# Layer 0's gated product moved from GpSimd to VectorE

**Trace summary.** How to read it: one execution, slowest core, us unless ns; L and a number is a source line. 1 busy time by engine, 2 the same in 40 slices (tenths; PEclk the granted TensorE clock), 3 DMA queues, 4 the chain that set the end, 5 groups by cost and what they waited for, 6 DMA issues and landing times. The chain is left out here.

```text
span 1241.1 us, 17686 instructions
## 1 busy us (share of the span) xinstructions
PE 1009.1 (81%) x5184; PEld 790.7 (64%) x5185; DVE 811.6 (65%) x1852; ACT 545.5 (44%) x775; POOL 529.1 (43%) x497
## 2 busy tenths in 40 slices
PE   2688898979898897989556778678647999999996
PEld 2566676758676675767323344445436889999996
DVE  3547687776868787675458888889742444554554
ACT  2544445453544445344146455554214344444441
POOL 2152626263352626245027758889830222222222
PEclk9888998988879898999667888888667999999999
DMA  6100000000000000000080000000025611111110
GB/s 230 23 1 14 1 15 1 6 10 0 14 0 14 1 11 3 4 10 1 0 277 0 1 0 18 17 17 18 32 71 188 215 58 37 34 34 41 33 34 5
DMA packets 31012, 46.16 MB, mean 37 GB/s; under 512 B 4653, under 2 KB 24750, under 8 KB 30704
## 3 DMA queue, kind: packets, MB, share of 16 engines
q1 hardware_dynamic: 21360, 31.47, 8.6%
q0 software_dynamic: 3408, 8.43, 1.8%
q10 hardware_dynamic: 6192, 5.68, 1.8%
HBM read 34.38 MB, written 11.05 MB: 37 GB/s over the span
## 5 line engine op out<-in xcount | busy, mean ns | idle before, releaser
L933 PE MATMUL l_bank<-l_split 128*128 128x512 f32 (+1 forms) x624 | 151.9, 388 | 10.0 <-DVE l_split L789 7.0
L2063 PE MATMUL moe_hidden<-l_buffers,xres 128*128 128x128 f32 x1248 | 148.7, 279 | 0.6 <-ACT xres L1994 0.6
L2063 PEld LDWEIGHTS moe_hidden<-l_buffers,xres 128*128 128x128 f32 x1248 | 145.4, 195 | 1.1 <-ACT xres L1994 1.0
L2072 PE MATMUL moe_out<-l_buffers 128*128 x624 | 141.0, 380 | 0.0
L933 PEld LDWEIGHTS l_bank<-l_split 128*128 128x128 f32 x624 | 112.4, 209 | 39.9 <-issue 16.2
L2072 PEld LDWEIGHTS moe_out<-l_buffers 128*128 128x128 f32 x624 | 115.8, 191 | 14.0
L742 DVE SCALAR_TENSOR_TENSOR l_buffers<-l_bank,l_buffers 128x511 f32<-128x511 f32 (+2 forms) x120 | 89.0, 748 | 37.3 <-ACT l_buffers L577 34.5
L1762 PE MATMUL l_bank<-l_buffers 128*128 128x512 f32 x192 | 102.1, 683 | 11.5 <-issue 6.2
L2000 ACT ACTIVATE l_buffers<-l_buffers 128x1024 f32<-128x1024 f32 x39 | 41.2, 1057 | 158.8 <-DVE l_buffers L2018 158.8
L1964 POOL TENSOR_TENSOR l_buffers<-l_buffers 128x1 f32<-128x1 f32 x39 | 22.2, 568 | 186.8 <-DVE l_buffers L2034 186.8
L1046 PE MATMUL l_bank<-l_buffers 128*128 128x256 f32 x256 | 76.5, 450 | 18.6 <-ACT l_buffers L624 14.9
(11 more groups left out here) (263 smaller groups left out, 2196.0 us busy)
## 6 DMA issues: line engine op xcount, KB each, us to landing
l_buffers<-in_w SPq DMA_DIRECT2D x16, 1024.0 KB, 6.0
l_buffers<-slots ACTq DMA_DIRECT2D x39, 129.0 KB, 2.2
xres<-in_x SPq DMA_DIRECT2D x1, 3584.0 KB, 17.4
l_buffers<-in_w_in SPq DMA_DIRECT2D x1, 1160.0 KB, 8.3
l_buffers<-in_tables SPq DMA_DIRECT2D x1, 1032.0 KB, 6.4
l_buffers<-l_buffers SPq DMA_DIRECT2D x8, 128.0 KB, 2.2
l_split<-l_own_hi SPq DMA_DIRECT2D x8, 128.0 KB
l_split<-l_own_lo SPq DMA_DIRECT2D x8, 128.0 KB
```

The source lines that it names most:

```text
L933: ins = mm(ps, a, b, start=(i == 0), stop=(i + 1 == len(pairs)))
L2063: ins = mm(hidden_t[s.par][:, f * P:(f + 1) * P], w1_now[:, s.par, k * FF + f * P:k * FF + (f + 1) * P], x_t[:, s.par, k], start=(k == 0), ...
L2072: ins = mm(outs[s.par][:, 0:D], h_t[:, s.par, f], weights[:, bass.ds(e * EXPERT_COLS + (KD * FF + f * D), D)], start=(f == 0), stop=(f == ...
```

**Timings so far.**

| what | before |
|---|---|
| median of 3 runs | 1250.79 us |
| lowest and highest | 1249.31, 1253.79 us |
| the profiled execution's own time | 1242.94 us |
| its span in the profile | 1241.1 us |
| mean granted TensorE clock | 0.888 |
| busy in the span: TensorE, VectorE | 1009.1 us (81%), 811.6 us (65%) |
| busy in the span: ScalarE, GpSimd | 545.5 us (44%), 529.1 us (43%) |
| from 60 to 560 us: TensorE, VectorE | 434.31 us, 361.26 us busy |
| from 60 to 560 us: ScalarE, GpSimd | 238.25 us, 217.12 us busy |
| L506, the product on GpSimd | 32 times, 62.2 us, 66.8 to 587.2 us in the span |

**Task.**

```python
z = zxbcdt[..., :D_INNER]
...
y = _ssd(xs * dt[..., None], dt * A, Bm, Cm)
y = y + D_skip[None, None, :, None] * xs
y = y.reshape(b, l, D_INNER)
yg = y * jax.nn.silu(z)
yg = yg * jax.lax.rsqrt(jnp.mean(jnp.square(yg), -1, keepdims=True) + RMS_EPS) * norm_w
return x + yg @ out_proj_w.T
```

**Change tried.** The product of y and the gate is issued by VectorE in `chunk(j)`, after the evacuation of the state and before the multiply of the next chunk's mix. ScalarE's sum of squares waits for its own last use of the same scratch tile.

```diff
             def gated(j):
                 if j:
                     inverse_rms(j - 1)
-                ssd.taken(pool, s, f"y{j}")
-                ssd.taken(pool, s, f"z{j}")
-                nc.gpsimd.tensor_tensor(yg[:, j % 2], y[:, j % 2], z[:, j % 2], ALU.mult).then_inc(yg_ready.sem, 1)
...
             def square_of(j):
                 act.wait_ge(yg_ready.sem, yg_ready.upto(s, j + 1))
+                if j or not first(s, 0):
+                    act.wait_ge(ms_ready.sem, ms_ready.upto(s, j))
                 nc.scalar.activation(square, yg[:, j % 2], ACT.Square, scale=float(INNER) ** -0.5,
...
                     ssd.drain(ins, f"state{j}")
-                    multiply(s, j + 1)
                 else:
                     y_chain.end()
+                ssd.taken(dve, s, f"y{j}")
+                ssd.taken(dve, s, f"z{j}")
+                nc.vector.tensor_tensor(yg[:, j % 2], y[:, j % 2], z[:, j % 2], ALU.mult).then_inc(yg_ready.sem, 1)
+                if j + 1 < TILES:
+                    multiply(s, j + 1)
                 if j:
                     residual(j - 1)
```

**Estimate beforehand.** TensorE was taken to set layer 0's pace, its longest stop being the normalisation. Some 3 us more in chunk 0, about zero in chunk 2, less 1.3 us direct wait gave plus 1.7 us: 1252.5 us, range 1244 to 1260.

**Outcome.** New time over old: 1.0075, so slower.

The changed kernel takes 1259.07 us, the median of 17 runs, against 1249.40 us for the kernel before in as many runs beside it: a ratio of 1.0075, 95% interval 1.0056 to 1.0094. The medians lie 9.7 us apart, and the interval stands for 7 to 12 us. A ratio leaves out the executions that are more than 1.5% above the quickest of the same kernel.

The account below looks back on a forecast made before the run.

Parts of the forecast that it names:

- the case that had been given 3 chances in 10: Whole kernel: the outcome slower than the kernel before, beyond the band of within 0.3%; chance 0.30.
- the slower rival: Layer 0: the product's 0.65 us delays both waited-for chains in full, in 7 or 8 sequences; 1260 us; slower given 0.30.
- the sum: Layer 0: some 3 us more in chunk 0, about zero in chunk 2, less 1.3 us direct wait; about plus 1.7 us.
- GpSimd's queue does not run dry: Chunk 0: next multiplies move up, so the four normalisation pieces still meet four GpSimd operations; running dry would give 1242 us.
- plus 0.4 us in each of 7 sequences: Chunk 0: the product holds GpSimd's L464 back 0.65 us, a shorter operation in line saves about 0.25; some 3 us.
- its 0.7 us wait in chunk 2: Chunk 2: VectorE's tiny L766 saves 0.7 us, the new product costs 0.65 on the same chain; about zero.
- The direct wait of 1.3 us: Layer 0: TensorE's stop for the product itself, 1.3 us, goes away.
- two chains: Layer 0: the chains to TensorE's waits for the normalisation (chunk 0) and the dt series (chunk 2), each delayed 0.65 us.

**Why the prediction was right in its range and wrong in its middle.**

It forecast 1252.5 us, within 0.3% of the kernel before as the likeliest, and a range of 1244 to 1260 us. The time came out at 1259.07 us: inside the range with under 1 us to spare, in the case that had been given 3 chances in 10. The range held by the width that the slower rival gave it, and not by the sum.

**The main cause.** In chunk 0 of each sequence the product stands on VectorE ahead of the normalisation of the next sequence, for which TensorE stands still. It delays that normalisation, and TensorE's wait for it grew from 18.9 us to 31.6 us. With one such product merely added in that place and all else left as before, the kernel took 12 us more (1260.12 against 1248.09 us). With chunk 0's product alone moved it took 12 us more as well. With only the products of the other chunks moved, the ratio was 0.9993 (0.9963 to 1.0023), nothing clear of the noise. And with chunk 0's product on VectorE but behind the normalisation, the kernel took 1234.88 us.

**The place was right.** The prediction named TensorE's longest stop in layer 0, the wait for the normalisation, as the place where the change acts, and named the GpSimd queue beside it. That is right as a mechanism: the product holds up that normalisation, and GpSimd's queue does not run dry under it.

**The step that failed was its size:** plus 0.4 us in each of 7 sequences, 3 us in all. The normalisation is four pieces of 256 columns on VectorE; ahead of it stand the copy of the state, now the product, and the multiply of the next chunk's mix. From the end of that copy to TensorE's transposes of the normalised rows, the traces show plus 10.8 us in sum (37.6 to 48.4 us), of which 4.3 us belong to one sequence that had happened to pass quickly in the profile before. The six others grew by 6.5 us, 1.1 us each. Against the kernel with only the other chunks moved, which has no such quick sequence (40.3 us), it is plus 8.1 us. The estimate assumed two regularities that don't hold once the pieces start later:
- that the delay is the product's 0.65 us. It was 0.6 us in five sequences, but 1.5 us and 1.85 us in two, where the product took 1.04 and 1.07 us instead of 0.67 us beside GpSimd's operations and the multiply behind it 2.06 us instead of 1.21 us.
- that each of the four pieces gets its turn after one GpSimd operation. In four sequences it was so, 4.27 us for the four, even shorter than the usual 4.5 us. In three a single piece waited 4.12 to 4.19 us, through GpSimd operations one behind another.

**The clock was not in the sum, and its part stays open.** The prediction counted only wait time. In the profile after, the eight transposes behind the wait take 1.74 to 1.97 us in all seven sequences, behind idle times of 4.3 to 4.7 us; before, they took 1.09 us in five of the seven. Where they take 1.97 us the granted clock is 0.50, the lower of its two levels (505.9 to 507.8 us). From 60 us to the end of layer 0's work on TensorE the granted clock was 0.90 before and 0.88 after, and the same matmuls were busy 9.5 us longer, beside 7.5 us more idle time. But that profile of before was a quick execution, and other pairs speak against the clock as a necessary part. The kernel with only the other chunks moved had the same 0.88 and the same busy time (475.1 against 474.2 us); against it, the 8 us more of the change in this stretch are all idle time, 66.0 to 74.8 us. The kernel with one product merely added had a median granted clock of 0.887 over its six executions, against 0.883 for the kernel before, and took 12 us more all the same. Its one profiled execution shows the other split (70.4 us idle, 481.6 us busy at 0.86), so how the loss divides between idle time and clock differs between executions.

**The savings mattered little.** That the tiny operation of the dt series loses its 0.7 us wait in chunk 2 was right: 876 ns before, 163 ns after. TensorE's wait for that series was 7.0 us before and 5.9 us after, where zero change had been forecast; but it was 5.7 us with all products still on GpSimd and one added, so the fall cannot be put down to the move. The direct wait of 1.3 us for the product went. Moving chunks 1 to 3 came out even within the noise, as the idle time of VectorE let one expect.

**The slower rival was the better account.** It said that the product delays the chain in full with nothing given back, and 1260 us. The time is close to it, but partly for another reason: it charged two chains, and the loss is on one, in chunk 0, where a sequence pays more than the product's length.

**Two engines that hold each other up.** In the traces VectorE and GpSimd delay each other by whole operations: the multiply goes from 1.21 to 2.06 us, a piece of the normalisation from 0.40 to 1.13 us, and GpSimd's scaled copy from 1.04 to 3.14 us. The Trainium skill, "SBUF — State Buffer", section "Who interferes with whom", says that GpSimd's only pair of SBUF ports is also VectorE's second pair, that this pair is an exclusive lock, that a VectorE instruction with two SBUF inputs contends with a GpSimd instruction that reads SBUF, that a tensor_scalar, as the pieces are, can contend in its two-port modes, and that issue order decides who blocks. The trace agrees on the blocking. By the starts in its rows the order is less plain: in one sequence of the changed kernel GpSimd's operation starts 0.42 us ahead of the product (352.23 and 352.65 us), and yet the product and the multiply take their usual 0.67 and 1.21 us while it takes 3.14 us. The experiments show that the place in VectorE's order matters, and not only its load: the same 8 products cost 12 us ahead of the normalisation and nothing behind it.

**What to carry to other kernels.**

An instruction moved to an engine that has idle time on average still lands at one point of that engine's list; look for what stands right behind it, and whether another engine is stopped for that. Here 24 of 32 moves cost nothing clear of the noise, and the 8 others cost 12 us when made alone, because they stood ahead of the one operation that TensorE waits for; with the same 8 put behind it the kernel came below its old time, for reasons that are only in part known. Where two engines block each other, a small delay can change which of them goes first, so a wait on such a pair is to be given a range rather than the length of the added instruction.

**What the runs showed that I had not expected.**

- Two engines that block each other do not take turns reliably. The same four pieces, 0.40 us each when nothing holds them up, took 2.09, 3.6, 4.27, 4.5, 5.2 or 5.8 us, for the same work, beside GpSimd's operations at different moments; in the longest case one piece waited 4.12 us, through four operations of GpSimd.
- Wait time on TensorE often came with a lower granted clock behind it. In the traces before and after, eight transposes took 1.09 us behind idle times of up to 3.3 us, and 1.74 to 1.97 us behind idle times of 4.1 to 4.7 us; one idle time of 3.5 us lay between, with 1.26 us. The other runs blur this: they have 1.09 us behind 3.86 us of idle time, 1.16 us behind 4.13 us and 1.33 us behind 4.58 us. So a long wait is not always followed by transposes at the lower level.
- One added product of 0.67 us in each sequence cost 12 us in all, about 1.7 us for each of the 7 sequences where it stood in TensorE's way.
